# Expert rows added in DRAM by the scatter, into four sums

### Which function is being tuned?

```python
x = hidden_states.reshape(-1, H)                       # 2048 tokens, 256 wide
shared = silu(x @ sg_w.T) * (x @ su_w.T) @ sd_w.T
topk_w, topk_i = lax.top_k(masked_scores, K)           # K = 6
topk_w = topk_w / (topk_w.sum(axis=-1, keepdims=True) + 1e-08)
comb = zeros((T, E)).at[arange(T)[:, None], topk_i].add(topk_w)
h = silu(einsum('th,eih->eti', x, eg_w)) * einsum('th,eih->eti', x, eu_w)
routed = einsum('eti,ehi,te->th', h, ed_w, comb)
return (shared + routed).reshape(B, S, H)
```

### What does the change do?

The scatter adds to what lies in DRAM. `ys` becomes four arrays of one row a token, with 128 rows for the empty ones; tile j of a turn adds into array j mod 4, after the last scatter into the same array has landed. The arrays are filled with zeros ahead, one in each of four steps of the attention pipeline. At the end four rows a token are read, in two loads for each round, with eight buffers in place of seven.

```diff
-FG, FBUF = 2, 7
+FG, FBUF = 2, 8
+NACC = 4
-        ys = nc.dram_tensor("ys", [T * TOPK + RING * P, D], F32).ap()
+        ys = nc.dram_tensor("ys", [NACC, T + P, D], F32).ap()
...
+            def zero(c):
+                sp.dma_start(ys[c].rearrange("(n p) d -> p n d", p=P),
+                             padrow[:, 0:D].unsqueeze(1).broadcast_to([P, T // P + 1, D])).then_inc(zero_out, 16)
...
+                    if i == 5 and rep in ZEROING:
+                        zero(ZEROING.index(rep))
...
-            for k in range(RING // PICK):
-                sp.wait_ge(put_ok[k], TILES // RING * PICK * 16)
+            for c in range(NACC):
+                sp.wait_ge(sum_ok[c], TILES // NACC * 16)
             for n in range(NT // FG):
                 if n >= FBUF:
                     sp.wait_ge(fin_ok, n - FBUF + 1)
-                sp.dma_start(fin[n % FBUF], ys[n * FG * P * TOPK:(n + 1) * FG * P * TOPK, :]
-                             .rearrange("(n p k) d -> p n k d", p=P, k=TOPK)).then_inc(fin_in[n % FBUF], 16)
+                for i in range(FG):
+                    at = (n * FG + i) * P
+                    sp.dma_start(fin[n % FBUF][:, i], ys[:, at:at + P, :].rearrange("c p d -> p c d"))\
+                      .then_inc(fin_in[n % FBUF], 16)
...
-            const(pool.iota(dest_i[:, :, :], pattern=[[TOPK * P, NT], [1, TOPK]], base=-int(NOROW), channel_multiplier=TOPK))
+            const(pool.iota(dest_i[:, :, :], pattern=[[P, NT], [0, TOPK]], base=-int(NOROW), channel_multiplier=1))
-            const(pool.iota(spare_i[:, :], pattern=[[P, RING]], base=T * TOPK, channel_multiplier=1))
+            const(pool.iota(spare_i[:, :], pattern=[[0, RING]], base=T, channel_multiplier=1))
...
-            def put(g, j):
+            def put(g, j, first=False):
+                c = j % NACC
+                if not first:
+                    pool.wait_ge(sum_ok[c], (g * (RING // NACC) + j // NACC) * 16)
                 pool.wait_ge(te_ok, g * RING + j + 1)
                 apart(pool)
-                pool.indirect_dma_start(ys, bass.IndirectOffsetOnAxis(row_u[:, j:j + 1], 0), y_t[j], None)\
-                    .then_inc(put_ok[j // PICK], 16)
-
+                pool.indirect_dma_start(ys.rearrange("c r d -> (c r) d"), bass.IndirectOffsetOnAxis(row_u[:, j:j + 1], 0), y_t[j], None,
+                                        element_offset=c * (T + P) * D, compute_op=ALU.add).then_inc(sum_ok[c], 16)
+
+            pool.wait_ge(zero_out, NACC * 16)
             for j in range(RING):
-                put(0, j)
+                put(0, j, j < NACC)
...
                 if rep >= RING:
-                    dve.wait_ge(put_ok[k], g * PICK * 16)
+                    for c in range(NACC):
+                        dve.wait_ge(sum_ok[c], ((g - 1) * (RING // NACC) + k + 1) * 16)
...
-                half_k = TOPK // 2
-                dve.tensor_tensor(f[:, :, 0:half_k, :], f[:, :, 0:half_k, :], f[:, :, half_k:TOPK, :], ALU.add)\
+                half_k = NACC // 2
+                dve.tensor_tensor(f[:, :, 0:half_k, :], f[:, :, 0:half_k, :], f[:, :, half_k:NACC, :], ALU.add)\
                    .then_inc(fin_v, 1)
-                dve.wait_ge(fin_v, 3 * n + 1)
-                dve.tensor_tensor(f[:, :, 0, :], f[:, :, 0, :], f[:, :, 1, :], ALU.add).then_inc(fin_v, 1)
-                dve.tensor_tensor(tiles, tiles, f[:, :, 2, :], ALU.add).then_inc(fin_v, 1)
-                dve.wait_ge(fin_v, 3 * n + 3)
-                dve.tensor_tensor(tiles, tiles, f[:, :, 0, :], ALU.add).then_inc(fin_ok, 1)
+                dve.wait_ge(fin_v, 2 * n + 1)
+                dve.tensor_tensor(tiles, tiles, f[:, :, 0, :], ALU.add).then_inc(fin_v, 1)
+                dve.wait_ge(fin_v, 2 * n + 2)
+                dve.tensor_tensor(tiles, tiles, f[:, :, 1, :], ALU.add).then_inc(fin_ok, 1)
```

More of the change, by code:

```diff
@@ L173, in tower @@
         Ks = [carve(H * S // 2).bitcast(BF16).rearrange("p (h s) -> p h s", h=H) for _ in range(2)]
-        fin = [flat[:, i * FG * TOPK * D:(i + 1) * FG * TOPK * D].rearrange("p (n k d) -> p n k d", n=FG, k=TOPK)
+        fin = [flat[:, i * FG * NACC * D:(i + 1) * FG * NACC * D].rearrange("p (n k d) -> p n k d", n=FG, k=NACC)
                for i in range(FBUF)]
-        assert FBUF * FG * TOPK * D <= (SCAN_RING + 1) * SCAN_ROWS * D
+        assert FBUF * FG * NACC * D <= (SCAN_RING + 1) * SCAN_ROWS * D
         V = [sb(f"V{i}", [P, QT, H, VW]) for i in range(2)]
@@ L372, in tower @@
         pick_v = sem("pick_v")
-        put_ok = [sem(f"put_ok{i}") for i in range(RING // PICK)]
+        sum_ok = [sem(f"sum_ok{c}") for c in range(NACC)]
+        zero_out = sem("zero_out")
         fin_in = [sem(f"fin_in{i}") for i in range(FBUF)]
@@ L458, in tower @@
         assert len(PADDING) == NPAD
+        ZEROING = PADDING
+        assert len(ZEROING) == NACC
         @block.sync
@@ L1352, in _ @@
                 apart(dve)
-                dve.wait_ge(fin_in[n % FBUF], (n // FBUF + 1) * 16)
+                dve.wait_ge(fin_in[n % FBUF], (n // FBUF + 1) * FG * 16)
                 tiles = emb[:, n * FG:(n + 1) * FG, :]
                 f = fin[n % FBUF]
-                half_k = TOPK // 2
-                dve.tensor_tensor(f[:, :, 0:half_k, :], f[:, :, 0:half_k, :], f[:, :, half_k:TOPK, :], ALU.add)\
+                half_k = NACC // 2
+                dve.tensor_tensor(f[:, :, 0:half_k, :], f[:, :, 0:half_k, :], f[:, :, half_k:NACC, :], ALU.add)\
                    .then_inc(fin_v, 1)
-                dve.wait_ge(fin_v, 3 * n + 1)
-                dve.tensor_tensor(f[:, :, 0, :], f[:, :, 0, :], f[:, :, 1, :], ALU.add).then_inc(fin_v, 1)
-                dve.tensor_tensor(tiles, tiles, f[:, :, 2, :], ALU.add).then_inc(fin_v, 1)
-                dve.wait_ge(fin_v, 3 * n + 3)
-                dve.tensor_tensor(tiles, tiles, f[:, :, 0, :], ALU.add).then_inc(fin_ok, 1)
+                dve.wait_ge(fin_v, 2 * n + 1)
+                dve.tensor_tensor(tiles, tiles, f[:, :, 0, :], ALU.add).then_inc(fin_v, 1)
+                dve.wait_ge(fin_v, 2 * n + 2)
+                dve.tensor_tensor(tiles, tiles, f[:, :, 1, :], ALU.add).then_inc(fin_ok, 1)
         @block.tensor
```

### What does the profiler show before the change?

How to read it: one execution, slowest core, us unless ns; L and a number is a source line. 1 busy time by engine, 2 the same in 40 slices (tenths; PEclk the granted TensorE clock), 3 DMA queues, 4 the chain that set the end, 5 groups by cost and what they waited for, 6 DMA issues and landing times.

```text
span 886.0 us, 16489 instructions
## 1 busy us (share of the span) xinstructions
PE 596.1 (67%) x3937; PEld 456.3 (51%) x3937; DVE 606.2 (68%) x1672; ACT 427.4 (48%) x719; POOL 345.5 (39%) x376
## 2 busy tenths in 40 slices
PE   2130000337888878787867737899999999999983
PEld 1120000214545554454534337788888888888882
DVE  5689999244466867667677374666676666666578
ACT  3677772205645554454543310556555555555410
POOL 7850000201202526353541555355555555555500
PEclk9999999958879686978987657999999999999996
DMA  8999992266656162635660213655675655555396
GB/s 324 408 421 425 426 403 101 43 140 92 130 126 72 65 85 84 79 91 70 113 166 23 77 64 114 173 164 173 198 223 170 184 182 165 152 151 163 94 405 255
DMA packets 71884, 154.93 MB, mean 175 GB/s; under 512 B 10590, under 2 KB 53909, under 8 KB 67974
## 3 DMA queue, kind: packets, MB, share of 16 engines
q1 hardware_dynamic: 55846, 114.67, 45.8%
q0 software_dynamic: 13056, 36.55, 11.4%
q10 hardware_dynamic: 2942, 3.25, 1.0%
HBM read 153.63 MB, written 45.56 MB: 225 GB/s over the span
## 4 chain that ended last, share of the span: by engine, by line
PE 44%; DVE 26%; issue 10%; DMA 6%; ACT 6%; POOL 3%; SPq 2%; ACTq 1%; DVEq 0%; POOLq 0%
PE pT L1583 16%; DVE ring L930 10%; PE pF L1591 6%; DMA ring<-in_table 4%; PE pF L1487 3%; PE pS L1573 3%; PE pC L1450 2%; PE pF L1513 2%; ACT ring L861 2%; DVE nmax L1064 2%; POOL xs L668 2%; PE pF L1371 2%; DVE ring L1357 2%; DMA ring<-parts 1%; PE pT L1430 1%
## 5 line engine op out<-in xcount | busy, mean ns | idle before, releaser
L710 POOL DMA_INDIRECT ys<-ring x160 | 153.6, 960 | 136.9 <-DVE ring L1314 71.6
L1583 PE MATMUL pT<-ring 128*128 128x128 f32 x1280 | 173.9, 279 | 16.1 <-ACT ring L861 10.4
L1583 PEld LDWEIGHTS pT<-ring 128*128 128x128 f32 x1280 | 155.3, 191 | 28.6 <-ACT ring L861 18.7
L1064 DVE TENSOR_REDUCE nmax<-pS 128x2 f32<-128x512 f32 x128 | 86.9, 688 | 96.8 <-PE pS L1390 90.5
L861 ACT ACTIVATE ring<-ring 128x768 f32 x160 | 133.8, 837 | 20.7 <-PE pF L1591 15.5
L668 POOL DMA_INDIRECT xs<-x,slot_u x96 | 94.9, 988 | 66.5 <-DVE slot_u L1203 39.9
L732 ACT ACTIVATE ring<-ring 128x3072 f32<-128x3072 f32 (+3 forms) x36 | 89.8, 2502 | 44.1 <-DMA ring<-in_table 44.1
L930 DVE TENSOR_TENSOR ring<-ring 128x3072 f32<-128x3072 f32 (+3 forms) x32 | 98.9, 3089 | 7.8 <-ACT ring L732 6.6
L1321 DVE TENSOR_TENSOR ring<-ring,pT 128x128 f32<-128x128 f32 x160 | 45.6, 285 | 79.2 <-ACT ring L846 78.3
L1591 PE MATMUL pF<-ring 128*128 128x256 f32 x320 | 95.7, 381 | 0.3 <-DVE ring L1321 0.3
L846 ACT ACTIVATE ring<-pT 128x128 f32<-128x128 f32 x160 | 44.1, 275 | 98.6 <-PE pT L1583 98.6
(11 more groups left out here) (256 smaller groups left out, 1020.0 us busy)
## 6 DMA issues: line engine op xcount, KB each, us to landing
ring<-in_experts SPq DMA_DIRECT2D x160, 384.0 KB
ring<-in_table SPq DMA_DIRECT2D x30, 1536.0 KB, 13.9
ring<-xs SPq DMA_DIRECT2D x160, 137.0 KB
ring<-parts SPq DMA_DIRECT2D x96, 128.0 KB, 5.5
ring<-ys SPq DMA_DIRECT2D x8, 1536.0 KB, 17.4
xs<-padrow SPq DMA_DIRECT2D x4, 2192.0 KB, 10.5
ys<-ring POOLq DMA_INDIRECT x160
ring<-in_table SPq DMA_DIRECT2D x3, 768.0 KB, 6.0
```

The source lines that it names most:

```text
L710: pool.indirect_dma_start(ys, bass.IndirectOffsetOnAxis(row_u[:, j:j + 1], 0), y_t[j], None)\
L1064: dve.tensor_reduce(nmax[:, i, :], pS[i % 2][:, :].rearrange("p (t k) -> p t k", t=QT), AX_X, ALU.max, negate=True).then_inc(max_ok, 1)
L1583: ins = pe.matmul(pT[j % 2][:, w * P:(w + 1) * P], stage[j % NSTAGE][:, c * 2 * P + w * P:c * 2 * P + (w + 1) * P], xT_t[j % 2][:, c * P:( ...
```

### How long did it take before?

| what | value |
|---|---|
| median of 3 runs | 891.58 us (890.85 to 891.76) |
| profiled execution | 887.8 us, span 886.0 us |
| granted TensorE clock, mean | 0.892 |
| busy in 700 to 800 us: PE, DVE, ACT, POOL | 93.95, 68.14, 58.25, 55.28 us |
| busy in 600 to 700 us: PE | 93.54 us |
| scatters into ys: count, first and last start | 160, 561.9 and 837.9 us |
| GpSimd busy in one scatter (its descriptors) | 0.96 us |
| DMA, 850 to 860 us | 421 GB/s |
| reads of ys: count, KB each, us from issue to landing | 8, 1536.0 KB, 6.5 to 26.0 |

### Did it help?

The kernel now needs 1.7% more time.

The changed kernel takes 905.33 us (902.28 to 909.63, 4 runs); the kernel before, beside it, takes 891.22 us. The ratio is 1.0167, 95% interval 1.0121 to 1.0212: slower by 14 us. The profiled execution spans 903.4 us, where before had 886.0.

A forecast was written before the change was run, and what follows sets the result against it. TensorE was taken to limit the expert tile loop and VectorE the last 40 us. From 891.6 us, 10 saved in the final rounds, 2 added for reads and 1 for fills gave 884.6, predicted 885 us, range 877 to 915.

The forecast's parts named there:

- So the loop keeps its pace: In the loop over 160 expert tiles: TensorE stays the limit, at 1.74 us a tile, with no time lost.
- The landing: Adding scatter in the tile loop: lands in an estimated 4 to 5 us, fitting the 5.5 us before VectorE's pick.
- The rival named for the other side: Tile loop: adding scatter needs over 5.5 us under load; at 7 us some 50 us lost, 935 us; slower given 0.33.
- The final rounds: Eight VectorE rounds at the end: shorter first addition, one addition gone, 1.27 us a round, about 10 us saved in all.
- reads in pieces of 1 KB: Row reads at the end: 20 us and hidden at 421 GB/s, 40 us at the padding's pace; 2 us charged.
- The zero fills: Four fills ahead of loads of Q and K, each about one 10.5 us padding write: mostly hidden, 1 us charged.

### Why was the prediction wrong?

The kernel was forecast to become faster, from 891.6 to 885 us, and became slower, from 891.2 to 905.3 us. Main cause, shown: the adding scatter takes GpSimd 1.552 us to issue, the plain one 0.96 us. With the 0.30 us between two scatters that makes 1.857 us a tile, more than TensorE's 1.74 us, and GpSimd became the limit of the 160-tile loop: 302.3 us from the first to the last scatter, before 276.0. Taking the add alone out gave 0.958 us a scatter, a loop of 283.0 us and 885.5 us in all; putting it alone into the kernel before gave 1.552 us, a loop of 301.8 us and 914.4 us in all. With the add in every other scatter, where GpSimd needs 3.1 us for two tiles and TensorE 3.5, the loop took 285.4 us. Each length of a loop is from one profiled execution, each total a median of several.

Point by point, with what was forecast first:

- "So the loop keeps its pace", the step by which the 160-tile loop was to stay at TensorE's 1.74 us a tile, is the one that failed. The prediction priced the landing of the add and gave GpSimd's time to issue a scatter, 0.96 us, no term. That operation had changed too, and its room was small: 1.74 - 0.30 = 1.44 us, while it went to 1.55. In the sum 19.3 us (159 x 1.857 = 295.3, less 276.0) belong there.
- The landing was put at 4 to 5 us, with 5.5 us of room between the scatter and VectorE's pick of row numbers that needs it. The room was read at one of the roomiest picks; at every second pick of the kernel before it was about 4.6 us, so a landing of 4 to 5 us did not surely fit. Behind the last scatter, with no tiles left to load, the landing took 3.86 us, before 2.47. Under load it was longer: in the changed kernel one pick stood 1.47 us for a scatter that had started 6.2 us earlier, and 26 picks stood 20.6 us in all. The rival named for the other side, an adding scatter that needs over 5.5 us and costs some 50 us, thus played a part, but by at most the 7 us that the loop takes beyond GpSimd's pace: with half the bytes in each row VectorE still stood 16.8 us, and the loop took 295.8 us, GpSimd's 295.3 almost exactly. With full rows the 7 us are there with the add put alone into the kernel before too (301.8 us). Whether it is the landing itself, the load on the DMA engines (0.89, before 0.58, with half rows 0.71), or TensorE's granted clock (0.96 from 576 to 620 us and 0.98 to 700 us in the changed kernel, 0.96 and 1.00 with the add alone, 1.00 in the kernel before and with half rows) wasn't told apart.
- The final rounds were to save 10 us and lose 2 of them to reads in pieces of 1 KB. Round by round it was 4.39 to 3.25 us, 1.14 where 1.27 was forecast. The reads were slower than at 6 KB: with the DMA engines full (1.00 to 1.10) the changed kernel moved 313, 349 and 359 GB/s in the three stretches of 10 us from 870 us, the kernel before 421 and 412 from 850 us. They held up VectorE only at the first and the last round, 0.58 and 0.81 us. From the first round to the end it was 8.4 us less, so this part of the forecast was right in its mechanism and close in size. Another 1.8 us, not forecast, came off between the last scatter and the first round, though the last scatter landed later; that makes the 10.2 us from the last scatter to the end (48.0 to 37.8).
- The zero fills were charged with 1 us. The loop began 1.4 us later, but its start varies by 9 us between the profiles, with fills and without, so no run shows what they cost.
- Not foreseen and hidden here: VectorE waits for four semaphores in each pick in place of one. In the kernel before this alone cost 7 us (283.4 us of loop in place of 276.0, 894.9 us in place of 888.4). In the changed kernel GpSimd is slower than that loop anyway: with the add put alone into the kernel before, and one wait in each pick, the loop was as long (301.8 us). But the waits take most of what a cheaper scatter would give back: without the add the kernel comes only to 0.9968 (0.9932 to 1.0004) of the time before, in spite of an end shorter by 9 us (39.0 us from the last scatter, before 48.0).

So the sum of the profiled executions is +1.4 ahead of the loop, +19.3 for GpSimd's time in the scatters, +6.9 beyond GpSimd's pace, which all but went with half the bytes, -10.2 at the end: +17.4 us; the medians differ by 14.1 us.

What goes with GpSimd's longer time is a larger number of packets in its queue: 28,416 in the changed kernel, 13,056 without the add, 96 more for each of the 160 scatters; 20,736, half of that surplus, with the add in every other one. The sizes tell what they are. Against the same kernel without the add, the changed kernel has 20,480 more packets of 512 B to 2 KB, 128 for each scatter, and 5,120 fewer of 2 to 8 KB, 32 for each. An adding scatter of 128 rows thus moves one row of 1 KB a packet, the plain one four rows. That GpSimd's time grows because of these packets is likely and not shown: no plain scatter with one packet a row was run. The Trainium skill, page "DMA: Bandwidth & Descriptors", section "SWDGE vs HWDGE vs iDMA", says that GpSimd's cores work out the descriptors in software and that a packet is preferably at most 4096 B, which four rows of 1 KB just fill; the plain scatter's 32 packets for 128 rows agree with that, and the adding scatter's 128 stay far below it. The same page of the Trainium skill, section "Anatomy of one DMA — SWDGE (gpsimd) path", calls the time of descriptor generation small and variable and says that many can be emitted before it shows; here 0.59 us more for each scatter of 128 rows decided the outcome, and the measurement stands.

### What carries over to other kernels?

Price a changed DMA twice: by what it costs the engine that issues it, and by its landing. When an engine issues one operation per step, compare its busy time plus the gap between two of them (here 0.96 + 0.30 us) with the step (1.74 us): the difference, not the idle share over the span, is the room that a costlier form has. Read the room for a landing at several steps of the loop, not at one: here it was 5.5 us at one pick and 4.6 us at every second one. Count the waits added to the engine that serves the limit as well; three of them cost 0.14 to 0.19 us each time here, about 6 us over 38 picks, and a saving of 10 us behind the loop is soon spent at 160 small steps within it.

### What did the runs show of the hardware?

- An indirect scatter of 128 rows with an add in DRAM held GpSimd for 1.55 us, the plain one for 0.96 us, and the adding one took the same with rows of 512 B as with rows of 1 KB.
- The add raised the load on the DMA engines by more than its bytes tell: GpSimd's queue shows 36.55 MB with and without it, and 23.1% of 16 engines' time in place of 11.5%. It moved one row of 1 KB a packet, the plain scatter four.
- While the rows were read back in pieces of 1 KB, the full DMA engines moved 313 to 359 GB/s; with pieces of 6 KB they moved 412 to 421 GB/s.
- Three more semaphore waits ahead of one VectorE instruction cost 0.14 to 0.19 us together, though the gaps had the same length where the trace names a scatter's landing and where it doesn't, and with one wait at the same place it shows no wait for a scatter.
